# Six weight loads moved behind the first chunk's rows, with a counter of their own, at the head of stage three

## The chip, the cores and the metric

The kernel runs on one core of one Trainium2 chip. The metric is the device time of one execution in microseconds; lower is better.

## What is computed

A two-layer network on an input of 4 sequences × 1024 tokens × 256 features, in fp32. Layer 0 is an attention block with a small "quantum" feature score, followed by an integer-weight gated feed-forward; layer 1 is a gated linear recurrence with a feed-forward, followed by a mixture of eight experts. After each of the four parts stands a residual and a layer normalisation. The part that matters here is the end of the attention block and the feed-forward behind it:

```
attn = heads @ Wo + bo
x1   = layernorm(x + attn, g1, beta1)
qm   = (x1 @ W1 + b1) @ Wm + bm
qe   = tanh(qm) * cos(qm * pi / 4)
out  = layernorm(x1 + ((qe @ Wqo + bqo) @ W2 + b2), g2, beta2)
x    = layernorm(x + out)                       # then the gated feed-forward with int32 weights
```

## The kernel before

Each engine has a program of its own, and they meet only through counting semaphores. There are five stages: projections (one), scores and attention for 16 pairs of heads (two), the output projection, the two norms and the gated feed-forward (three), the recurrence (four) and the experts (five). Stage two ends with `meet`: each engine drains, adds one to a counter and waits until all five have done so. SP has waited before for the last attention rows to be in DRAM.

Stage three works on eight chunks of 512 tokens, two of them in flight. It begins with a prologue for chunk 0, written out by hand, in which the weights are folded as well, and goes on in a loop that prepares the next chunk while the current one is in the feed-forward. Per engine the prologue is:

- **SP** (lines 554 to 590): six loads of weights that stage three needs but that found no room during stage two: `wo` (the matrix Wo, 256 KB) and `bo_b`, `g1_b`, `be1_b`, `g2_b`, `be2_b` (five vectors, each spread over all 128 partitions, 128 KB each). Then `load3(0, 0)` and `load3(0, 1)`: the rows of chunk 0 and chunk 1, each of them four transfers of attention output (`att_pairs`, line 561) and one of the input x (line 563), counted in `c3_in[0]` and `c3_in[1]`. Then 41 loads for stage four (lines 578 to 586) and nine stores of zeros (lines 589, 590). SP issues strictly in this order.
- Ahead of the last pair of stage two SP has issued 25 other loads (lines 545 to 548): w1, w2, wm, wqo, the small biases and the three int32 matrices. They and the six late ones all add to one counter, `w3_in`.
- **POOL** (lines 698 to 709) fills four small tiles and one large one with constants (`memset`, one `iota`); the last memset, line 705, brings `prep_c` to 3. `pre_pool(0, 0)` then adds `bo_b` (line 721) and `be2_b` (line 723) to the chunk's x.
- **DVE** (lines 1440 to 1447) makes five semaphore increments, waits for `w3_in` and casts the three int32 matrices to fp32 (line 1447). `pre_dve_1(0, 0)` (lines 1492 to 1498) adds the result of the Wo product and normalises with `g1_b` and `be1_b`.
- **PE** waits for `w3_in` (line 1972) and `prep_c` (line 1973), turns w1 and wqo (lines 1976, 1978), waits until ACT has copied both (`prep_act`, lines 1018, 1019), then takes chunk 0: `pre_pe_1` turns its attention rows (line 2010), ACT copies them (line 1033), `pre_pe_2` multiplies by `wo` (line 2023). Then come `made_pe`, which folds the weights (lines 1984 to 1990), `pre_pe_3`, `weight_pe`, and so on up to line 2095.

The wait that the change takes apart, and what hangs on it:

```
W3_IN = 16 * (15 + 2 * FK)                                    # line 50: 31 loads, 16 each
dve.wait_ge(w3_in, W3_IN)                                     # line 1445, ahead of the casts
pe.wait_ge(w3_in, W3_IN)                                      # line 1972, ahead of turning w1
pe.wait_ge(prep_c, 3)                                         # line 1973
pe.wait_ge(prep_act, 2)                                       # line 2084, ahead of pre_pe_1(0, 0)
```

Of the kernel before, what the change touches and what calls it, by code (L numbers as in the profile page):

```python
# [12 lines left out]
P = 128  # L13
# [32 lines left out]
FF, FK, HID, HT = 1024, 8, 768, 6  # L46
LN_EPS = 1e-5
ROUND = 12582912.0
PI = 3.141592653589793
W3_IN = 16 * (15 + 2 * FK)  # L50
E, CAP = 8, 512
ROW = D + 1 + E
TOP_A, TOP_B = 13, 16
# [7 lines left out]
def now(per, n, k):  # L61

    return per * (n + 1) + k


def before(per, n, k):

    return per * n + k


def build_program(nc, t, out):
    ctx = ExitStack()
    with ctx:
        def sem(name):
            return ctx.enter_context(nc.semaphore(name))
# [7 lines left out]
        def bank(i, n=1):  # L83
            return banks[:, i * 512:(i + n) * 512]
# [26 lines left out]
        def take(n):  # L111
            nonlocal o
            o += n
            return fp(o - n, n)
# [60 lines left out]
        wo = take(KD * D).rearrange("p (k n) -> p k n", k=KD)  # L175
# [8 lines left out]
        bo_b, g1_b, be1_b, g2_b, be2_b = (take(D) for _ in range(5))  # L184
# [34 lines left out]
        rows = lambda w: w.rearrange("(k p) n -> p k n", p=P)  # L219
# [93 lines left out]
        c3_in = [sem("c3_in0"), sem("c3_in1")]  # L313
        x_out = [sem("x_out0"), sem("x_out1")]
        w3_in = sem("w3_in")
        prep_pe = sem("prep_pe")
        prep_act = sem("prep_act")
        prep_dve = sem("prep_dve")
# [130 lines left out]
        def _(sp):  # L449
# [101 lines left out]
            meet(sp, 1)  # L551


            for dst, src in ((wo, rows(t["L0_attn_Wo"])), (bo_b, t["L0_attn_bo"].partition_broadcast(P)),
                             (g1_b, t["L0_attn_g1"].partition_broadcast(P)), (be1_b, t["L0_attn_beta1"].partition_broadcast(P)),
                             (g2_b, t["L0_attn_g2"].partition_broadcast(P)), (be2_b, t["L0_attn_beta2"].partition_broadcast(P))):
                sp.dma_start(dst, src).then_inc(w3_in, 16)

            def load3(i, r):
                for hp in range(H // 2):  # L560
                    sp.dma_start(attc[r][:, :, hp * 64:(hp + 1) * 64],
                                 att_pairs[bass.ds(4 * i + hp, 1), r * CH:(r + 1) * CH, :].rearrange("o (j p) d -> p (o j) d", p=P)).then_inc(c3_in[r], 16)
                sp.dma_start(xc[r], x_tok[bass.ds(2 * i + r, 1)].rearrange("o p j n -> p (o j) n")).then_inc(c3_in[r], 16)
# [2 lines left out]
                sp.wait_ge(dve_out, now(5, n, 5))  # L566
                sp.dma_start(x_mid_c[bass.ds(n, 1)].rearrange("o p j n -> p (o j) n"), xo[r]).then_inc(x_out[r], 16)

            for r in range(2):
                load3(0, r)  # L570

            col = lambda w, k: w.rearrange("(k p) -> k p", p=P)[k].unsqueeze(1)
            for dst, src in ((in_w, rows(t["L1_attn_in_W"])), (dt_w, rows(t["L1_attn_dt_W"])), (b_w, rows(t["L1_attn_b_W"])),
# [90 lines left out]
        def _(pool):  # L664
# [49 lines left out]
            def power(done, out_, in_):  # L714
                pool.tensor_tensor(out_[:, 0:TPC], in_[:, 0:TPC], half[:, 0:TPC], ALU.pow).then_inc(done, 1)

            def pre_pool(i, r, beside=None):
                n = 2 * i + r
                pool.wait_ge(c3_in[r], C3_IN * (i + 1))
                pool.wait_ge(dve_pre, before(23, n, 1))  # L720
                pool.tensor_tensor(xbo, xc[r], wide(bo_b), ALU.add).then_inc(pool_pre, 1)
                pool.wait_ge(dve_pre, before(23, n, 19))
                pool.tensor_tensor(xb2, xc[r], wide(be2_b), ALU.add).then_inc(pool_pre, 1)
                for k in (4, 17, 22):
                    pool.wait_ge(dve_pre, now(23, n, k))
                    power(pool_pre, rstd, var)
                    if k == 4 and beside:
                        beside()

            def ffn_pool(i, r):  # L730
                n = 2 * i + r
                pool.wait_ge(dve_out, now(5, n, 4))
                power(pool_ffn, rstd_f, var_f)

            pre_pool(0, 0)
            with pool.Fori(0, B - 1) as i:
                for r in range(2):
# [112 lines left out]
            for e in range(E):  # L850
                r = e % 2
# [379 lines left out]
        def _(dve):  # L1231
# [211 lines left out]
            for r in range(2):  # L1443
                dve.sem_inc(x_out[r], 16)
            dve.wait_ge(w3_in, W3_IN)
            for w in range(3):
# [123 lines left out]

            dve.memset(qeT[0:NQ + 1], 1.0).then_inc(qe_one, 1)
            dve.wait_ge(qe_one, 1)
            for part in (pre_dve_1, pre_dve_2, pre_dve_3, pre_dve_4):
                part(0, 0)
            with dve.Fori(0, B - 1) as i:
# [179 lines left out]
            for e in range(E):  # L1755
                r = e % 2
# [39 lines left out]
        def _(pe):  # L1796
# [174 lines left out]
            pe.sem_inc(ffn_pe, 7)  # L1971
            pe.wait_ge(w3_in, W3_IN)
            pe.wait_ge(prep_c, 3)
# [6 lines left out]
            def made_pe():  # L1980
                pe.wait_ge(prep_act, 2)
                for m in range(KD):
                    for k in range(FK):
                        pe.matmul(bank(5)[:, m * NQ:(m + 1) * NQ], w1T[:, k, m * P:(m + 1) * P], wm[:, k, :], start=(k == 0), stop=(k == FK - 1))
                for k in range(FK):
                    pe.matmul(bank(5)[0:NQ, 2 * NQ:2 * NQ + 1], wm[:, k, :], b1c[:, k:k + 1], start=(k == 0), stop=False)
                pe.matmul(bank(5)[0:NQ, 2 * NQ:2 * NQ + 1], bm[0:1], ones[0:1, 0:1], start=False, stop=True)
                for k in range(FK):
                    pe.matmul(bank(6)[0:NQ + 1, 0:D], wqoT[:, k, :], w2[:, k, :], start=(k == 0), stop=False)
                pe.matmul(bank(6)[0:NQ + 1, 0:D], last_row[0:1], b2[0:1], start=False, stop=True).then_inc(prep_pe, 1)  # L1990
# [16 lines left out]
            def flip(dst, src, done):  # L2007
                for k in range(KD):
                    for j in range(TPC):
                        last = pe.transpose(dst[:, k * CH + j * P:k * CH + (j + 1) * P], src[:, j, k * P:(k + 1) * P], ident)  # L2010
                last.then_inc(done, 1)

            def pre_pe_1(i, r):
                n = 2 * i + r
                pe.wait_ge(c3_in[r], C3_IN * (i + 1))
                pe.wait_ge(dve_pre, before(23, n, 14))
                flip(bank(0, 2), attc[r], pre_pe)

            def pre_pe_2(i, r):
                pe.wait_ge(act_pre, now(5, 2 * i + r, 1))  # L2020
                for j in range(TPC):
                    for k in range(KD):
                        last = pe.matmul(bank(2, 2)[:, j * D:(j + 1) * D], aT[:, k, j * P:(j + 1) * P], wo[:, k, :],
                                         start=(k == 0), stop=(k == KD - 1))
                last.then_inc(pre_pe, 1)
# [57 lines left out]

            pe.wait_ge(prep_act, 2)
            pre_pe_1(0, 0)
            pre_pe_2(0, 0)
            made_pe()
            pre_pe_3(0, 0)
# [183 lines left out]
            for e in range(E):  # L2272
                r = e % 2
# [42 lines left out]
```

## Time and profile before

| | |
|---|---|
| device time, median of 3 runs | 2122.26 us (2121.04 to 2125.53) |
| the profiled execution | 2125.96 us, its span 2124.4 us |
| PE busy | 1804.0 us, 85% of the span |
| DVE, ACT, POOL busy | 66%, 53%, 16% |
| mean granted TensorE clock | 0.936 of full speed |

The profile is of one execution; its times are microseconds from the start of the span, and the head of stage three lies at 1010 to 1072. In a row "L1976" is line 1976 of the kernel. PE is TensorE's matmul side, and a transpose is a matmul there; "SPq" is the queue in which SP issues transfers, "POOLq" and "DVEq" are the engines' own instruction queues. In the chain of waits each piece is a start, a length, and the work or the queue that set the end at that time. In a view in order of time, the bracket at the end of a row gives how long the engine was idle before and what ended it.

### The profile page before, as it was taken

Reading aid. Unit: us, or ns where it says so; the run is one execution under the profiler, and the core shown is the slowest. Engines: PE = TensorE matmul, PEld = TensorE weight load, DVE = VectorE, ACT = ScalarE, POOL = GpSimd, SP = SyncE. Lnnn points to the kernel's source line nnn. Section 1 sums busy time; section 2 is a strip of 40 time slices with the busy share of each in tenths; the row PEclk is TensorE's granted clock in tenths of the full one; section 3 lists DMA queues with packets and bytes.
Section 4 is the critical chain, followed back from the end, with each engine's and each line's share of the span. In section 5 each row is a group of like instructions: output and inputs, shape, how many; then the busy total and the mean of one; then the engine's idle time right before and its main releaser. Section 6 shows DMA issues by size and latency. Waiting matters only on the chain.

```text
span 2124.4 us, 30005 instructions
## 1 busy us (share of the span) xinstructions
PE 1804.0 (85%) x8787; PEld 1052.4 (50%) x8787; DVE 1411.2 (66%) x2541; ACT 1121.9 (53%) x1626; POOL 334.6 (16%) x252
## 2 busy tenths in 40 slices
PE   8976999999999999998679999998979796639893
PEld 5652455555555555454445555555464654515551
DVE  5877988988998888895357776755466656311113
ACT  3557999999999999996211111132415051101113
POOL 0000000000000000000111211112324454322222
PEclk9996999999999999999689999999999897869997
DMA  5652222222222222232700110100010201214445
GB/s 145 170 161 72 68 70 73 70 68 68 66 66 67 66 66 67 66 97 60 226 21 11 52 49 18 50 11 0 30 40 30 71 18 57 67 59 100 105 103 169
DMA packets 157438, 152.62 MB, mean 72 GB/s; under 512 B 57096, under 2 KB 127616, under 8 KB 157381
## 3 DMA queue, kind: packets, MB, share of 16 engines
q1 hardware_dynamic: 144388, 134.65, 20.5%
q0 software_dynamic: 10240, 16.95, 3.6%
q10 hardware_dynamic: 2752, 0.34, 0.1%
q8 instruction: 27, 0.44, 0.1%
q14 instruction: 31, 0.25, 0.0%
HBM read 97.58 MB, written 54.44 MB: 72 GB/s over the span
## 4 chain that ended last, share of the span: by engine, by line
PE 42%; issue 23%; DVE 16%; ACT 9%; POOL 5%; SPq 2%; DMA 2%; POOLq 1%; DVEq 1%; ACTq 0%
PE banks L1949 7%; PE banks L1894 6%; PE banks L2284 5%; PE banks L2114 5%; DVE arena L1392 4%; DVE arena L1408 3%; ACT arena L974 3%; PE banks L1907 3%; PE banks L2290 3%; PE banks L1918 2%; PE banks L1929 1%; ACT arena L953 1%; PE banks L1826 1%; POOL x_by_expert L750 1%; PE banks L2167 1%
## 5 line engine op out<-in xcount | busy, mean ns | idle before, releaser
L1392 DVE SCALAR_TENSOR_TENSOR arena<-arena,banks 128x1024 f32<-128x1024 f32 x256 | 309.3, 1218 | 52.1 <-ACT arena L974 51.5
L1408 DVE CUSTOM_DVE_ANT_0 arena<-arena,banks 128x1024 f32<-128x1024 f32 x256 | 306.0, 1218 | 26.0 <-PE banks L1949 10.2
L988 ACT ACTIVATE arena<-arena 128x1024 f32<-128x1024 f32 x256 | 291.8, 1144 | 18.8 <-DVE arena L1408 17.1
L1894 PE MATMUL banks<-arena 128*128 128x128 f32 x2048 | 274.0, 277 | 12.7 <-ACT arena L953 6.6
L1949 PE MATMUL banks<-arena 128*128 128x512 bf16 x1024 | 259.1, 384 | 21.4 <-DVE arena L1408 12.3
L974 ACT ACTIVATE arena<-banks 128x1024 f32<-128x1024 f32 x256 | 263.4, 1035 | 18.7 <-PE banks L1929 17.8
L1894 PEld LDWEIGHTS banks<-arena 128*128 128x128 f32 x2048 | 225.5, 141 | 91.3 <-issue 74.5
L2114 PE MATMUL banks<-arena 128*128 128x512 f32 x448 | 205.2, 619 | 13.9 <-ACT arena L1097 7.2
L953 ACT ACTIVATE arena<-banks 128x512 f32<-128x512 f32 x336 | 193.6, 606 | 9.2 <-PE banks L1894 9.1
L2058 PE MATMUL banks<-arena 128*128 128x512 f32 x384 | 177.0, 612 | 8.7 <-DVE arena L1533 6.4
L1949 PEld LDWEIGHTS banks<-arena 128*128 128x128 bf16 x1024 | 85.4, 99 | 169.7 <-DVE arena L1408 78.0
L2114 PEld LDWEIGHTS banks<-arena 128*128 128x128 f32 x448 | 88.0, 198 | 126.9 <-issue 109.8
L1907 PE MATMUL banks<-arena 128*32 128x512 f32 x1024 | 136.2, 604 | 1.3 <-ACT arena L960 1.3
L1358 DVE COPY arena<-banks 128x512 f32<-128x512 f32 x176 | 118.0, 685 | 25.1 <-PE banks L1894 25.0
L1929 PE MATMUL banks<-arena 64*128 64x512 bf16 x512 | 103.1, 400 | 35.6 <-DVE arena L1392 30.3
L2058 PEld LDWEIGHTS banks<-arena 128*128 128x128 f32 x384 | 73.3, 196 | 97.8 <-issue 83.7
L2284 PE MATMUL banks<-arena 128*128 128x512 f32 x256 | 113.8, 603 | 8.9 <-ACT arena L1217 8.9
L683 POOL DMA_DIRECT2D arena<-v_pairs x16 | 14.4, 903 | 658.6 <-PE banks L1907 575.8
L1761 DVE TENSOR_TENSOR arena<-banks,arena 128x512 f32<-128x512 f32 x32 | 22.1, 691 | 139.2 <-ACT arena L1222 139.2
L1056 ACT ACTIVATE arena<-banks 128x512 f32<-128x512 f32 x48 | 28.5, 597 | 157.7 <-PE banks L2058 157.6
L1487 DVE TENSOR_SCALAR arena<-arena 128x256 f32<-128x256 f32 x160 | 77.4, 552 | 39.0 <-POOL arena L755 20.3
L2010 PE MATMUL banks<-arena 128*128 128x128 f32 x256 | 36.4, 295 | 66.3 <-issue 31.3
(229 smaller groups left out, 2550.7 us busy)
## 6 DMA issues: line engine op xcount, KB each, us to landing
arena<-in_L_attn_x SPq DMA_DIRECT2D x16, 512.0 KB, 4.9
arena<-q_planes SPq DMA_DIRECT2D x64, 128.0 KB
arena<-k_planes SPq DMA_DIRECT2D x64, 128.0 KB
q_planes<-arena SPq DMA_DIRECT2D x16, 384.0 KB, 3.0
k_planes<-arena SPq DMA_DIRECT2D x16, 384.0 KB, 4.3
arena<-fq_planes SPq DMA_DIRECT2D x128, 48.0 KB
arena<-q_planes SPq DMA_DIRECT2D x32, 192.0 KB
arena<-k_planes SPq DMA_DIRECT2D x32, 192.0 KB
```

What stands on the lines that cost most here:

```text
L953: act.activation(pT[k // 4 % 2][:, 4 * h:4 * h + 4, (k % 4) * P:(k % 4 + 1) * P], bank(4 + h).rearrange("p (t n) -> p t n", t=4), ACT.Copy ...
L974: act.activation(sn[u % 2], bank(2 * (u % 2), 2), ACT.Sin, scale=SIN_SCALE).then_inc(sin_made, 1)
L988: act.activation(logits[:, u, :], logits[:, u, :], ACT.Exp, scale=-1.0, bias=nmax[:, u:u + 1], accum_out=rsum[:, u:u + 1]).then_inc(exp_ma ...
L1392: dve.scalar_tensor_tensor(out=logits[:, u, :], in0=sn[u % 2], scalar=10.0, in1=bank(2 * (u % 2), 2), op0=ALU.add, op1=ALU.mult).then_inc( ...
L1408: dve.tensor_tensor_reduce(out=logits[:, u, :], in0=logits[:, u, :], in1=bank(2 * (u % 2), 2), scale=1.0, scalar=3.0e38, op0=ALU.add, op1= ...
L1894: last = pe.transpose(bank(4 + part)[:, j * P:(j + 1) * P], logits[:, k, c:c + P], ident)
L1907: last = pe.matmul(bank(6)[HD * j:HD * (j + 1), :], v_pair[:, tt, HD * (q // 2):HD * (q // 2 + 1)], pT[q % 2][:, tt, :], start=(tt < 4), s ...
L1929: last = pe.matmul(bank(2 * (u % 2) + c), fq[hh][64 * c:64 * c + 64, st * P:(st + 1) * P], fk[hh][64 * c:64 * c + 64, :], start=True, stop ...
L1949: last = pe.matmul(bank(2 * (u % 2) + c), qs[hh][:, a, st * P:(st + 1) * P], ks[hh][:, a, c * 512:(c + 1) * 512], start=(a == 0), stop=(a ...
L2058: last = pe.matmul(bank(at + 2 * (m % 2)), w[:, k, m * P:(m + 1) * P], xpT[r][:, k, :], start=(k == 0), stop=(k == KD - 1))
L2114: last = pe.matmul(bank(at + c), w[:, k, m * P:(m + 1) * P], src[:, k, c * CH:(c + 1) * CH], start=(k == 0), stop=(k == KD - 1))
L2284: last = pe.matmul(bank(at + 2 * (m % 2)), w[:, k, m * P:(m + 1) * P], XT[:, k, :], start=(k == 0), stop=(k == KD - 1))
```

## The change

`w3_in` counts only the 25 early loads, so PE's turning of w1 and DVE's casts wait for these alone. The six late loads add to a new counter, `late3_in`. SP issues the rows of chunk 0 first, then the six, then the rows of chunk 1. Three new waits for `late3_in` stand on POOL ahead of `pre_pool(0, 0)`, on DVE behind the casts and ahead of `pre_dve_1(0, 0)`, and on PE between `pre_pe_1(0, 0)` and `pre_pe_2(0, 0)`.

```diff
-W3_IN = 16 * (15 + 2 * FK)
+W3_IN, LATE3_IN = 16 * (9 + 2 * FK), 16 * 6
...
+        late3_in = sem("late3_in")
...
-            for dst, src in ((wo, rows(t["L0_attn_Wo"])), (bo_b, t["L0_attn_bo"].partition_broadcast(P)),
-                             (g1_b, t["L0_attn_g1"].partition_broadcast(P)), (be1_b, t["L0_attn_beta1"].partition_broadcast(P)),
-                             (g2_b, t["L0_attn_g2"].partition_broadcast(P)), (be2_b, t["L0_attn_beta2"].partition_broadcast(P))):
-                sp.dma_start(dst, src).then_inc(w3_in, 16)
-
             def load3(i, r):
...
-            for r in range(2):
-                load3(0, r)
+            load3(0, 0)
+            for dst, src in ((wo, rows(t["L0_attn_Wo"])), (bo_b, t["L0_attn_bo"].partition_broadcast(P)),
+                             (g1_b, t["L0_attn_g1"].partition_broadcast(P)), (be1_b, t["L0_attn_beta1"].partition_broadcast(P)),
+                             (g2_b, t["L0_attn_g2"].partition_broadcast(P)), (be2_b, t["L0_attn_beta2"].partition_broadcast(P))):
+                sp.dma_start(dst, src).then_inc(late3_in, 16)
+            load3(0, 1)
...
+            pool.wait_ge(late3_in, LATE3_IN)
             pre_pool(0, 0)
...
             dve.wait_ge(qe_one, 1)
+            dve.wait_ge(late3_in, LATE3_IN)
             for part in (pre_dve_1, pre_dve_2, pre_dve_3, pre_dve_4):
                 part(0, 0)
...
             pre_pe_1(0, 0)
+            pe.wait_ge(late3_in, LATE3_IN)
             pre_pe_2(0, 0)
```

## Rows read from the trace of the kernel before

**Rows 1.** The page, busy time of each engine over the span.
```profile
PE 1804.0 (85%) x8787; PEld 1052.4 (50%) x8787; DVE 1411.2 (66%) x2541; ACT 1121.9 (53%) x1626; POOL 334.6 (16%) x252
```

**Rows 2.** The chain of waits, 1007 to 1034: start, length, what it is.
```profile
1007.26 3.44 POOLq L420
...
1013.08 5.43 DMA arena<-in_L_attn_beta
...
1018.56 3.68 PE banks L1976 x16
...
1023.22 1.88 ACT arena L1018
...
1025.27 1.98 PE banks L2010 x8
...
1027.27 1.03 ACT arena L1033
...
1028.35 6.13 PE banks L2023 x16
```

**Rows 3.** In order of time, SP's issues: start, length, line, tile, count.
```profile
968.42 0.43 SPq L548 DMA_DIRECT2D arena<-in_L_attn_bqo  x1
1010.71 0.39 SPq L557 DMA_DIRECT2D arena<-in_L_attn_Wo  x1
...
1013.08 1.27 SPq L557 DMA_DIRECT2D arena<-in_L_attn_beta  x1
1014.39 2.09 SPq L561 DMA_DIRECT2D arena<-att_pairs  x4
```

**Rows 4.** In order of time, POOL, 1010 to 1025.
```profile
1010.97 0.98 POOL L700 MEMSET arena<- 128x1060 f32 x1
1012.03 0.14 POOL L703 IOTA arena<- 128x4 int32 x1
1012.11 0.10 POOL L705 MEMSET arena<- 128x1 f32 x1
1023.15 1.99 POOL L721 TENSOR_TENSOR arena<-arena 128x1024 f32<-128x1024 f32 x1 [10.94 <-DMA arena<-in_L_attn_x]
```

**Rows 5.** In order of time, DVE: the casts; line 1487 beside POOL, then alone.
```profile
1018.53 2.70 DVE L1447 CAST arena<-arena 128x1536 f32<-128x1536 int32 x3 [11.55 <-DMA arena<-in_L_attn_beta]
...
1067.20 2.00 DVE L1487 TENSOR_SCALAR arena<-arena 128x256 f32<-128x256 f32 x1 [1.20 <-POOL arena L715]
...
1392.44 1.38 DVE L1487 TENSOR_SCALAR arena<-arena 128x256 f32<-128x256 f32 x4 [1.19 <-POOL arena L715]
```

**Rows 6.** The chain of waits at 1355: two of DVE's semaphore increments.
```profile
1355.09 0.02 DVEq L1579
...
1355.19 0.02 DVEq L1580
```

**Rows 7.** In order of time, POOL beside line 1487 at 1067.
```profile
1067.06 1.99 POOL L721 TENSOR_TENSOR arena<-arena 128x1024 f32<-128x1024 f32 x1
1069.02 2.04 POOL L723 TENSOR_TENSOR arena<-arena 128x1024 f32<-128x1024 f32 x1
```

**Rows 8.** Line 563, all eight issues of x, from issue to landing.
```profile
DMA to landing us min/median/max: 4.2/4.9/6.6
```

**Rows 9.** Windows of the head: busy times, granted clock, DMA share, GB/s.
```profile
core 0: us, PE busy (x) PEld busy (x) DVE busy (x) ACT busy (x) POOL busy (x), PEclk, DMA share, GB/s
...
1032.00:1034.00 2.00, 2.00 (x8) 1.65 (x7) 0.00 (x0) 0.00 (x0) 0.00 (x0) 0.69 1.01 266
1034.00:1036.00 2.00, 2.00 (x19) 1.95 (x18) 1.39 (x2) 0.00 (x0) 0.00 (x0) 1.00 0.47 16
1036.00:1038.00 2.00, 2.00 (x15) 2.00 (x14) 1.79 (x9) 0.00 (x0) 0.00 (x0) 0.67 0.14 1
...
1044.00:1048.00 4.00, 4.00 (x29) 2.63 (x27) 0.00 (x0) 1.54 (x5) 0.00 (x0) 1.00 0.72 272
```

**Rows 10.** In order of time, PE: line 2023 in the loop's first step.
```profile
1079.93 3.62 PE L2023 MATMUL banks<-arena 128*128 128x256 f32 x16
```

## The prediction

> **What bounds the kernel now.** I first read the page: TensorE is busy for 85% of the span [rows 1], so most of the time is matmul work which this change does not touch. What it does touch is the head of stage three, so next I read the chain of waits there [rows 2]. All engines meet at 1010.70 (POOL's drain is last). From there the chain runs through SP's issues into one transfer: the last of six late weights (be2_b), issued at 1013.08, lands 5.43 us later, at 1018.51. Only then does PE turn w1 (line 1976, 1018.56), because the counter w3_in holds the 25 loads made ahead together with these six. The 25 were all issued by 968.85, some 42 us earlier [rows 3]; none of the six is an input of the turning. After it the chain is short and strictly serial: PE turns, ACT copies (1023.22, 1.88 us), PE turns chunk 0's attention rows (1025.27), ACT copies (1027.27), PE multiplies by Wo (line 2023, 1028.35). From the start of line 1976 to that of line 2023 are 9.79 us, and no transfer is in them: the chunk's own rows came in time, the last at 1023.15, when POOL's line 721 starts [rows 4]. From 1028.35 to the loop the chain has only PE, ACT, DVE and POOL work, each step waiting for the one before, so what line 2023 gains the whole rest gains.
>
> **The change part by part.**
>
> 1. The wait for six weights ahead of line 1976 goes. What is late next is prep_c: POOL's last memset (line 705) ends at 1012.21 [rows 4]. With the 0.04 us from release to start that the chain shows (1018.51 to 1018.56), PE could begin at 1012.25 in place of 1018.56: 6.31 us earlier.
>
> 2. DVE's three casts (line 1447) wait for the same counter and move as well. This is the cost. Now they run at 1018.53 for 2.70 us, 0.90 each [rows 5], when POOL has nothing to do. Released at the meeting, DVE first makes five semaphore increments; such increments stand 0.10 apart [rows 6], so the first cast comes at about 1011.2, in the middle of POOL's large memset (line 700, 1010.97 to 1011.95), and ahead of the iota (0.14 us) and the small memset (0.10 us) for which PE waits. Casts beside memsets stand nowhere in this trace. The nearest rows are at 1067: DVE's line 1487, SBUF to SBUF like the casts, needs 1.38 us for four when alone, and 2.00 us for the first one alone when POOL's line 721 had begun 0.14 us before [rows 5, 7]. It ends just after POOL's 1.99 us, and POOL's next operation then starts at once and takes 2.04. So one engine's operation shuts the other's out, and the two take turns. Carried over: memset until 1011.95, cast 0.90, iota 0.14, cast 0.90, memset 0.10, release 0.04: PE begins at 1014.03, which costs 1.78 of the 6.31. The bounds are 0 (memsets don't mind) and the whole 2.70 plus some 0.05 of restarting (all three casts first). I take 1.78, since the rows at 1067 show turns. That leaves 4.53 us.
>    The Trainium skill, SBUF — State Buffer, section "SBUF: two separate sides", speaks against the change here: VectorE in a two-port mode and GpSimd share a pair of ports by an exclusive lock, held for a whole instruction by whichever came first. The rows at 1067 agree. By the rule the memsets must be held up, and the gain cannot be the full 6.31; by those rows alone, in which POOL adds two tensors, a memset might still go free.
>
> 3. Chunk 0's five transfers now go first. Four issues took 2.09 us [rows 3], so the one for x goes out at 1012.84. Issue to landing for this line is 4.2 to 6.6 us [rows 8], so it lands at 1017.0 to 1019.4. PE needs it 6.71 us after its start, when ACT has copied w1T, so at 1020.74: hidden by 1.3 us at least. Without the collision of step 2 it would be needed at 1018.96, and the slow end would show by 0.5.
>
> 4. The six weights come behind them, before line 2023. In the old order the same eleven transfers had all landed by 1023.15 [rows 4]. For the other bound: the six took 7.80 us from first issue to last landing (1010.71 to 1018.51) [rows 2, 3]; started at 1013.25, that is 1021.05. They are needed at 1014.03 + 9.79 = 1023.82, so 0.7 to 2.8 us of cover, and I cost them at nothing. If the memsets go free the need is at 1022.04 and up to 1.1 us would show.
>
> 5. The three new waits. PE's stands between turning and multiplying, where it waits about 1.0 us for ACT's copy anyway; behind it is the whole prologue. DVE's stands after the casts, where DVE idles until line 2023 is done. POOL's holds line 721 (and 723, 2 us each) until at most 1023.15, and DVE wants their result only after line 2023, at about 1030. A semaphore instruction is 0.02 to 0.05 us: nothing.
>
> 6. SP issues as many transfers as before, so chunk 1's five and the stage four loads behind them keep their times; chunk 1 is first wanted at line 721 after 1062.
>
> 7. The TensorE clock. The granted clock rose from its lower level (0.5, 1.2 GHz) to 2.4 GHz at about 1033.2 (0.69 as a mean over 1032 to 1034), fell when the narrow matmuls after line 2023 came (0.67 in 1036 to 1038), and was full again by 1044 [rows 9]. The rise came 4.9 us into line 2023, whose 16 matmuls took 6.13 us here and 3.62 in the loop's first step [rows 2, 10]. Work that is moved can meet the rise earlier or later; I cost that at nothing and keep half of those 2.5 us, 1.3, on each side.
>
> Sum: 6.31 − 1.78 = 4.53 us. The profiled execution took 2125.96 us (span 2124.40), which would become 2121.43. It stands 3.70 above the median of the runs shown; I have no row that places this difference in this head, so I take the same step from the median: 2122.26 − 4.53 = 2117.7.
>
> **The rivals.**
>
> *POOL's memsets are not held up.* PE starts at 1012.25; the weights or ACT then release line 2023 between 1022.04 and 1023.19, say 1022.5: gain 5.8, 2116.4. For it: a memset reads nothing, and only POOL's two-input operations stand beside DVE's in the trace. Against it: the turns at 1067. Chance 0.20.
>
> *All three casts go first.* DVE has them back to back in its queue and the port pair does not pass to POOL between them: PE starts at 1011.95 + 2.70 + 0.35 = 1015.0, gain 3.55, 2118.7. For it: a cast follows a cast without a gap, three in 2.70 us [rows 5]. Against it: at 1067 the turn passed after each operation, though there POOL was first. Chance 0.18. By the Trainium skill's exclusive lock (the same page and section) this order is as possible as the forecast's.
>
> *The weights become the wait.* If the queue serves the six only after x has landed (1012.84 + 4.9 = 1017.74) and they then need their 7.80 us, they land at 1025.54, and line 2023 starts at 1025.6: gain 2.75, 2119.5. For it: the 256-byte pieces of att_pairs stand in front. Against it: the eleven had all landed by 1023.15 in the old order. Chance 0.13.
>
> *Slower.* PE's new wait in front of line 2023 is the place. SP has chunk 1's five transfers and 41 loads for stage four queued right behind the six; if these share the engines so evenly that the six end only with the burst, which runs until about 1034 (266 GB/s in 1032 to 1034, then 16) [rows 9], line 2023 starts at 1034.0 and not at 1028.35: 5.7 us late, 2128. It decides from 1028.35 on. Against it: in the old order the first six landed 4.6 us ahead of x behind them. Chance 0.04.
>
> *It does not do what it says.* If one of the 25 early loads were still out at 1010.7, nothing would move: 2122.3. With 42 us since the last issue, 0.03.
>
> **How the numbers follow.** The forecast has 0.42. Range: the quickest rival less the clock's 1.3 is 2115.1, the late weights plus 1.3 are 2120.8; with 0.4 on each side for the median of runs that spread over 4.5 us, 2114.7 to 2121.2. The slow rival and part of the idle one stay outside. A measurement of this kernel can tell about 0.2% from no change, here 4.24 us, and my forecast of 4.53 lies right at that line. So, with the clock either way, about 0.6 of the forecast counts as faster (0.25), 0.9 of the free memsets (0.18), 0.3 of the three casts first (0.06) and 0.1 of the late weights (0.02): 0.51. Slower gets 0.05, the rest, 0.44, is no change to be told.
>
> **What would show it.** In the changed profile line 1976 should start near 1014 after the same meeting, released by POOL's line 705 and not by a transfer; the iota or the last memset should stand late, between casts, or the first cast should last until line 700 ends. Line 2010 should be released by ACT, line 2023 by ACT and not by a DMA. Line 2023 should start about 13.1 us after the meeting (17.65 before), and the distance from there to the loop should be the old one but for the clock. A DMA as the releaser of line 2023 would be the third rival; memsets at their old times the first.

## The result and the profile after

| | before | after |
|---|---|---|
| device time, median of 7 runs each | 2122.6 us (2121.04 to 2128.7) | 2114.61 us (2112.8 to 2117.93) |
| ratio | | 0.9959, 95% interval 0.9947 to 0.9971 |
| the profiled execution | 2125.96 us | 2114.14 us, its span 2112.6 us |
| mean granted TensorE clock | 0.936 | 0.941 |

By the ratio, which is one of means, the change brings 8.7 us (6.2 to 11.2); the two medians differ by 8.0. The forecast was 4.53, and its range ended at 2114.7, just above the median that was measured.

Times in the head are counted here from SP's first issue behind the meeting (1010.71 before, 1009.94 after), since the spans don't begin alike. The chain of waits of the changed kernel, 1011 to 1028 (start, length, what it is), answers to [rows 2]:

```profile
1011.26 0.07 POOL arena L703
...
1011.34 0.73 POOL arena L705
...
1012.20 3.64 PE banks L1978 x16
...
1016.83 1.88 ACT arena L1019
...
1018.88 1.98 PE banks L2012 x8
...
1020.88 1.03 ACT arena L1034
...
1022.05 5.16 PE banks L2025 x16
```

There is no transfer in it any more. PE turns w1 (line 1978, the old 1976) 2.26 us behind SP's first issue; it was 7.85. The Wo product (line 2025, the old 2023) starts at 12.11; it was 17.63. So 5.52 us came out of the wait, one more than the forecast had. The reason is in the same profile in order of time, POOL and then DVE, against [rows 4, 5]:

```profile
1010.20 0.98 POOL L700 MEMSET arena<- 128x1060 f32 x1
1011.26 0.78 POOL L703 IOTA arena<- 128x4 int32 x1
1011.34 0.71 POOL L705 MEMSET arena<- 128x1 f32 x1
...
1010.46 3.27 DVE L1448 CAST arena<-arena 128x1536 f32<-128x1536 int32 x3 [4.24 <-POOLq L421]
```

The three casts take 3.27 us in place of 2.70, the iota 0.78 in place of 0.14, the last memset 0.71 in place of 0.10: the engines do stand in each other's way. The large memset keeps its 0.98, and the first cast, which starts during it, is the longest of the three. The iota and the small memset overlap, and they end at 1012.04 and 1012.05. They wait for the first cast and go together; the second cast, which ends at 1012.86, is not waited for. So no second turn is paid.

That leaves 8.7 − 5.5, some 3 us, to be found. In this profile they lie in two places behind the start of the Wo product. From there to the b2 matmul (now line 1992) are 14.39 us in place of 16.67, and from the loop's first ffn_up matmul to the turning for the router, the whole loop, 318.96 in place of 321.30. The b2 matmul, before and after:

```profile
1045.01 0.59 PE L1990 MATMUL banks<-arena 1*9 1x256 f32 x2
```
```profile
1036.44 0.59 PE L1992 MATMUL banks<-arena 1*9 1x256 f32 x2
```

Windows of the changed kernel (columns as in [rows 9]):

```profile
1022.00:1026.00 4.00, 3.95 (x12) 3.29 (x13) 0.00 (x0) 0.00 (x0) 3.35 (x2) 0.62 1.00 324
1026.00:1030.00 4.00, 4.00 (x34) 3.87 (x32) 2.55 (x5) 0.00 (x0) 0.00 (x0) 1.00 1.06 367
```

The clock rose from its lower level to the full one 3.0 us into the Wo product, whose 16 matmuls took 5.16 us, against 4.9 us into it and 6.13 before [rows 2]. In the loop the granted clock differs at one place. PE in order of time, first of the kernel before (a stretch not shown above), then of the changed one; the place is some 107 us into the loop:

```profile
1182.03 1.09 PE L2010 MATMUL banks<-arena 128*128 128x128 f32 x8 [1.98 <-DVE arena L1467]
1182.96 5.29 PE L2058 MATMUL banks<-arena 128*128 128x512 f32 x8
```
```profile
1173.57 1.09 PE L2012 MATMUL banks<-arena 128*128 128x128 f32 x8 [1.88 <-DVE arena L1468]
1174.50 3.60 PE L2060 MATMUL banks<-arena 128*128 128x512 f32 x8
```

Before, PE waited 0.10 us longer, and the eight matmuls behind took 5.29 us in place of 3.60: the granted clock fell to the lower level there. Windows of the same place show it, before and after:

```profile
1183.50:1186.50 3.00, 3.00 (x5) 1.19 (x4) 0.00 (x0) 0.68 (x1) 0.00 (x0) 0.50 0.06 22
```
```profile
1174.50:1177.50 3.00, 3.00 (x9) 1.33 (x8) 0.00 (x0) 1.02 (x1) 0.00 (x0) 1.00 0.27 95
```

The 0.10 us come from DVE, between the statistics and their aggregate in front of it (before, then after):

```profile
1175.88 1.06 DVE L1452 BATCH_NORM_STATS2 arena<-arena 128x6 f32<-128x256 f32 x3
1177.20 0.38 DVE L1456 BATCH_NORM_AGGREGATE arena<-arena 128x2 f32<-128x6 f32 x4 [0.27 <-DVE arena L1452]
```
```profile
1167.86 0.73 DVE L1453 BATCH_NORM_STATS2 arena<-arena 128x6 f32<-128x256 f32 x2
1168.74 0.38 DVE L1457 BATCH_NORM_AGGREGATE arena<-arena 128x2 f32<-128x6 f32 x4 [0.15 <-DVE arena L1453]
```

DVE sat idle for 0.27 us before and for 0.15 after, with the same instructions around the place. Below, this loss of DVE is called the gap, and a drop of the granted clock inside the loop a fall. (Every profile also has a drop 302 to 306 us into the loop; it isn't counted.) The diff touches nothing in the loop. So three questions go to the experiments: is the collision what it looks like, are both halves of the change needed, and does the loop's gain belong to the change or to this execution.

### The profile page after: what moved, and what is told of

It is laid out like the page before. It is cut to its first block, busy times and chain, and to the rows that moved or that the text cites. A ratio compares the mean times of both kernels' runs of the same rounds, so it can differ in the third digit from the quotient of the medians.

```text
span 2112.6 us, 29960 instructions
## 1 busy us (share of the span) xinstructions
PE 1791.1 (85%) x8740; PEld 1048.0 (50%) x8787; DVE 1411.6 (67%) x2541; ACT 1122.2 (53%) x1626; POOL 335.6 (16%) x252
## 4 chain that ended last, share of the span: by engine, by line
PE 42%; issue 23%; DVE 17%; ACT 9%; POOL 5%; SPq 2%; DMA 1%; POOLq 1%; DVEq 1%; ACTq 0%
PE banks L1951 7%; PE banks L1896 6%; PE banks L2287 5%; PE banks L2117 5%; DVE arena L1393 4%; DVE arena L1409 3%; PE banks L1909 3%; ACT arena L975 3%; PE banks L2293 3%; PE banks L1920 2%; PE banks L1931 1%; ACT arena L954 1%; POOL x_by_expert L751 1%; PE banks L2170 1%; PE banks L1828 1%
## 5 line engine op out<-in xcount | busy, mean ns | idle before, releaser
L1409 DVE CUSTOM_DVE_ANT_0 arena<-arena,banks 128x1024 f32<-128x1024 f32 x256 | 306.1, 1218 | 26.0 <-PE banks L1951 10.3
L975 ACT ACTIVATE arena<-banks 128x1024 f32<-128x1024 f32 x256 | 263.1, 1034 | 18.6 <-PE banks L1931 17.7
L1951 PE MATMUL banks<-arena 128*128 128x512 bf16 x977 | 248.3, 383 | 27.3 <-DVE arena L1409 12.5
```

The costliest lines, as they stand in the source:

```text
L975: act.activation(sn[u % 2], bank(2 * (u % 2), 2), ACT.Sin, scale=SIN_SCALE).then_inc(sin_made, 1)
L1409: dve.tensor_tensor_reduce(out=logits[:, u, :], in0=logits[:, u, :], in1=bank(2 * (u % 2), 2), scale=1.0, scalar=3.0e38, op0=ALU.add, op1= ...
L1951: last = pe.matmul(bank(2 * (u % 2) + c), qs[hh][:, a, st * P:(st + 1) * P], ks[hh][:, a, c * 512:(c + 1) * 512], start=(a == 0), stop=(a ...
```

## The experiments

The median of the kernel before, measured beside each, was 2126.1 us for the first four kernels, 2123.39 for the next four and 2120.73 for the last three; ratios are to it.

**The changed kernel again.**

> The changed kernel once more, for a second profile. Times of the head are counted from SP's first issue behind the meeting. In the first profile of the changed kernel line 1978 starts at 2.26 (7.85 before), line 2025 at 12.11 (17.64 before), and the loop's first ffn_up matmul (line 2060) at 56.87 (64.67 before): 5.6 us come from the wait and 2.2 more appear behind line 2025, where TensorE's clock rose 3.0 us into line 2025 instead of 4.9. Theory A (the 2.2 is luck of where the clock rises): 2.3 and 12.1 come again, the rest of the head from line 2025 to line 2060 comes out anywhere between 42 and 48 us (44.8 and 47.0 so far). Theory B (the earlier start makes the clock rise earlier): 44.8 again within 0.5. Time 2114.6, 0.4% below the kernel before.

2118.3 us, ratio 0.9959 (0.9944 to 0.9975). w1 is turned at 2.26 again and the loop takes 318.57, but the Wo product starts at 12.88 and the way from there to the b2 matmul takes 17.28 us, 2.9 more than in the first profile of the same program:

```profile
1024.08 6.71 PE L2025 MATMUL banks<-arena 128*128 128x256 f32 x16 [2.86 <-DMA arena<-in_L_attn_beta]
```

Two things are to be seen. The last late weight released the product, not ACT: PE was idle for 2.86 us in place of 1.21. And the 16 matmuls took 6.71 us. So the 2.3 us that the first profile gained behind the Wo product are not the program's; the start of w1 and the loop's time come out the same.

**The split without the order**: the six weights go first again, the counter stays split.

```
-            load3(0, 0)
...
                 sp.dma_start(dst, src).then_inc(late3_in, 16)
+            load3(0, 0)
             load3(0, 1)
```

> The counter is split and the three new waits stand, but SP issues the six weights ahead of the chunk's rows as in the kernel before. Theory (the order of the loads is needed as well): PE turns w1 at 2.3 as in the changed kernel, is ready for the chunk's rows at 9.0, but they land only at about 12.4 as in the kernel before, so line 2025 starts at 12.4 + 3.1 = 15.5 instead of 12.1; gain over the kernel before 2.1 us, so about 0.1%, not to be told from none. Rival (the split alone does it, the rows come early enough anyway): line 2025 at 12.1 and the full gain of 0.4%.

2120.7 us, ratio 0.9974 (0.9965 to 0.9983). w1 at 2.26, the Wo product at 15.70.

```profile
1023.15 1.94 PE L2012 MATMUL banks<-arena 128*128 128x128 f32 x8 [5.91 <-issue]
```

The view names no releaser, but only the chunk's rows are waited for there; x was issued at 1016.43 and it was 1023.15 when PE went on. The wait moves by one step: of the 5.52 us some 2 are left at the Wo product. The time fell by more, 5.5 us (3.6 to 7.4) where 2.1 was expected. Its loop took 318.13 us in place of before's 321.30; the experiments with DVE's instructions below look at that.

**The order without the split**: one counter again, the six weights behind chunk 0's rows.

```
-W3_IN, LATE3_IN = 16 * (9 + 2 * FK), 16 * 6
+W3_IN = 16 * (15 + 2 * FK)
-                sp.dma_start(dst, src).then_inc(late3_in, 16)
+                sp.dma_start(dst, src).then_inc(w3_in, 16)
-            pool.wait_ge(late3_in, LATE3_IN)
+            pool.wait_ge(w3_in, W3_IN)
-            dve.wait_ge(late3_in, LATE3_IN)
-            pe.wait_ge(late3_in, LATE3_IN)
```

> One counter for all 31 loads again, but SP issues chunk 0's rows ahead of the six weights, so PE and DVE wait for all eleven transfers (POOL waits for the counter too, ahead of its first addition). Theory: the weights land at 11.4 as in the changed kernel, line 1978 starts there (7.85 before), line 2025 9.8 later at 21.2 (17.64 before): 3.5 us slower than the kernel before, +0.17%. Rival (the new order lets the loads run faster as a whole, so the change needs no split): line 1978 at 8 or earlier and the time as before or faster.

2128.17 us, ratio 1.0012 (1.0003 to 1.0021): slower than before. w1 at 12.41, the Wo product at 21.29. The order by itself puts the Wo product 3.7 us later than in the first profile of before; on top of the split it is worth 2.8 to 3.6 there (15.70 against 12.88 and 12.11). So the order is worth something only with the split, and the split without it gets 2 of the 5.5 us at the Wo product. The casts now meet POOL's two adds (DVE, then POOL):

```profile
1023.68 6.30 DVE L1447 CAST arena<-arena 128x1536 f32<-128x1536 int32 x3 [16.11 <-DMA arena<-in_L_attn_beta]
...
1023.73 2.76 POOL L720 TENSOR_TENSOR arena<-arena 128x1024 f32<-128x1024 f32 x1 [10.95 <-DMA arena<-in_L_attn_beta]
1026.47 2.70 POOL L722 TENSOR_TENSOR arena<-arena 128x1024 f32<-128x1024 f32 x1
```

**The casts behind POOL's constants.**

```
             dve.wait_ge(w3_in, W3_IN)
+            dve.wait_ge(prep_c, 3)
```

> The changed kernel with one more wait: DVE casts only when POOL's last memset is done (prep_c at 3), so they no longer stand beside the memsets. Theory (iota and last memset, 0.78 and 0.71 us long in the changed kernel against 0.14 and 0.10 before, are held up by the first cast): they come back to 0.14 and 0.10, line 1978 starts 0.7 earlier, at 1.5; line 2025 gains at most 0.5 of it, since the last weight lands at 11.5; time 0 to 0.6 us below the changed kernel. Rival (they are late for another reason, such as POOL's own restart): memsets as long as in the changed kernel and line 1978 at 2.3 or, behind the casts, later.

2115.07 us, ratio 0.9951 (0.9937 to 0.9964).

```profile
1012.57 0.14 POOL L703 IOTA arena<- 128x4 int32 x1
1012.65 0.10 POOL L705 MEMSET arena<- 128x1 f32 x1
...
1012.89 3.65 PE L1979 MATMUL banks<-arena 128*128 128x128 f32 x16 [5.83 <-POOL arena L705]
...
1024.64 5.93 PE L2026 MATMUL banks<-arena 128*128 128x256 f32 x16 [3.09 <-DMA arena<-in_L_attn_beta]
```

The iota and the memset have their 0.14 and 0.10 back, and w1 is turned at 1.64. So the collision is shown, and its price: 2.26 − 1.64 = 0.62 us. The Trainium skill, SBUF — State Buffer, section "SBUF: two separate sides", has the pair of ports held for a whole instruction by whichever engine came first; the traces agree (0.78 and 0.71 us beside a cast, 0.14 and 0.10 without). But what was gained ahead of w1 is lost in front of the Wo product, which waits for the last weight and starts at 13.38.

**One instruction of DVE more, in the kernel before.** It raises a counter that nobody waits for.

```
             dve.wait_ge(qe_one, 1)
+            dve.sem_inc(passed, 1)
             for part in (pre_dve_1, pre_dve_2, pre_dve_3, pre_dve_4):
```

> The kernel before with one more semaphore increment in DVE's program, on a counter that nobody waits for in this stage, in the prologue of stage three; nothing else. In the profiles of the kernel before and of e3 DVE loses 0.1 us (0.4 the first time) between bn_stats and bn_aggr at one place of the loop body (at 10, 101 and 193 us behind the loop's first ffn_up matmul); PE then idles 1.98 instead of 1.88 us, the granted clock falls once at about 107, and the loop takes 321.3 and 320.8 us from that matmul to the router's transposes. In the four profiles whose DVE program has one or two instructions more, the place is gone or stands elsewhere, the clock does not fall there, and the loop takes 318.1 to 319.0. Theory (the change won about 2 us by this side effect of its DVE wait): the loop takes 318 to 319 us here as well, and the time is 2 us (0.1%) below the kernel before, without any gain in the head (line 1976 still at 7.85 behind the meeting). Rival (the loop's 2.5 us come from the change's loads, or from chance): 321 us, time as before.

2121.84 us, ratio 0.999 (0.998 to 0.9999): 2.1 us (0.2 to 4.2) for an instruction that computes nothing. PE at the place in the loop:

```profile
1179.00 1.09 PE L2011 MATMUL banks<-arena 128*128 128x128 f32 x8 [1.88 <-DVE arena L1467]
1179.93 3.60 PE L2059 MATMUL banks<-arena 128*128 128x512 f32 x8
```

The 0.10 us are gone, there is no fall, and the loop takes 318.07 us. Nothing was gained in the head's wait: PE turns w1 at 9.04.

**One instruction of DVE less, in the changed kernel**: its new wait is taken out. DVE's work there still comes behind POOL's and PE's, which wait.

```
             dve.wait_ge(qe_one, 1)
-            dve.wait_ge(late3_in, LATE3_IN)
```

> The changed kernel without DVE's own wait for the late weights, which PE's wait covers, since DVE waits for PE's product: DVE's program is again as long as in the kernel before. Theory of the side effect: the 0.1 us place is back in the loop, the clock falls at about 107, the loop takes 320.5 to 321.3 us, and the time is about 2 us above the changed kernel: 0.3% below the kernel before instead of 0.41. Rival (the loop's gain belongs to the loads): 318 to 319 us and 0.41%. The head as in the changed kernel: line 1978 at 2.26.

2116.28 us, ratio 0.9976 (0.9965 to 0.9986): of 8.7 us 5.1 are left (3.0 to 7.4).

```profile
1173.72 1.09 PE L2011 MATMUL banks<-arena 128*128 128x128 f32 x8 [1.99 <-DVE arena L1468]
1174.64 3.60 PE L2059 MATMUL banks<-arena 128*128 128x512 f32 x8
```

The 0.10 us are back as expected, but the clock did not fall behind them in this execution, and the loop takes 318.65 us where 320.5 to 321.3 were expected. So the program sets where DVE loses its tenth of a microsecond, and the execution whether a fall follows. Two more profiles were taken for this.

**The kernel before, a second time.**

> The kernel before, profiled a second time. Theory A (the place of the 0.1 us gap is fixed by the program; whether the granted clock falls there is a matter of the execution): DVE's 0.67 to 0.68 us from the last statistics to their aggregate stand at the same place again, and PE's idle time of 1.98 us about 106 us behind the loop's first ffn_up matmul; the clock may fall there (that step of the loop 47.0 us) or not (45.2). Theory B (the gap is a matter of the execution too): it is missing or elsewhere. By either, the first ffn_up matmul starts 62 to 67 us behind SP's first issue, since the distance from the Wo product to the b2 matmul spreads by some 2 us each way.

```profile
1183.45 1.09 PE L2010 MATMUL banks<-arena 128*128 128x128 f32 x8 [1.99 <-DVE arena L1467]
1184.38 3.60 PE L2058 MATMUL banks<-arena 128*128 128x512 f32 x8
```

2123.86 us. The gap is there, the fall is not; the loop takes 319.09. The late weights came later than in the first profile: w1 at 9.19, the Wo product at 18.98.

**The changed kernel without DVE's wait, a second time.**

> The changed kernel without DVE's new wait, profiled a second time. Theory A: PE's idle time of 1.98 us about 106 us behind the first ffn_up matmul and DVE's 0.67 to 0.68 us stand at the same place again, the turning of w1 starts at 2.26 us; whether the clock falls there is open (it did in the profile of before and of e3, not in that of e6). If it falls, the stretch from the first ffn_up matmul to the router's turning is near 320.8 us, if not near 318.5. Theory B: the gap is not there.

2120.01 us, the loop 321.42. The gap is at its place again, and this time the clock fell, at a wait of PE 90 us further on, which DVE's next loss of 0.1 us had made longer (1.94; 1.78 in the first profile of the changed kernel):

```profile
1266.09 1.85 PE L2011 MATMUL banks<-arena 128*128 128x128 f32 x8 [1.94 <-DVE arena L1468]
1267.74 4.56 PE L2059 MATMUL banks<-arena 128*128 128x512 f32 x8
```

Taken together: the five profiles of programs with the gap at this place (before twice, the order alone, the changed kernel less one twice) have loops of 321.30, 319.09, 320.81, 318.65 and 321.42 us, 320.3 in the mean, three of them with a fall. The four without the gap (the changed kernel twice, the split alone, before plus one) have 318.96, 318.57, 318.13 and 318.07, 318.4 in the mean, and none has one. The two sets overlap a little (318.65 against 318.96), so 1.9 us is an estimate from nine executions.

The gap itself is not a matter of the execution. In all five it comes back once in each of the three rounds of the loop, some 90 us apart, with 0.54 us of DVE's idle time the first time and 0.27 afterwards. In the four profiles of kernels in which DVE also waits for `prep_c` (the casts behind POOL's constants, and the three below that build on it) it stands some 45 us later in each round. Their loops took 318.24, 319.66, 318.83 and 319.58 us; the second and the last had a fall.

**A counter for Wo alone**, with the casts behind POOL's constants: the Wo product needs one of the six.

```
-                sp.dma_start(dst, src).then_inc(late3_in, 16)
+                sp.dma_start(dst, src).then_inc(wo_in if dst is wo else late3_in, 16)
-            pe.wait_ge(late3_in, LATE3_IN)
+            pe.wait_ge(wo_in, 16)
```

> A version meant to be faster: e4 (casts behind the memsets), and Wo, the first of the six, with a counter of its own, for which alone PE waits ahead of the Wo product; the five vectors are waited for by POOL and DVE only. In the profiles so far the last vector landed 11.4, 12.9 and 13.4 us behind the meeting, and twice it was the releaser of the product. Theory: PE turns w1 at 1.64, the product starts at 11.5, released by ACT and not by a transfer, so 0.6 to 1.9 us earlier than in the changed kernel; time 1 us below e4, about 0.5 to 0.55% below the kernel before. Rival (Wo itself lands as late as the vectors, as the queue serves all six together): the product at 12 to 13.4, released by the transfer, no gain over e4.

```profile
1019.75 5.69 PE L2027 MATMUL banks<-arena 128*128 128x256 f32 x16 [1.21 <-ACT arena L1035]
```

ACT is the releaser again, and the product starts at 10.59, 2.8 us ahead of where it stood with the six together. The time did not follow: 2113.99 us, ratio 0.9963 (0.9949 to 0.9977), no better than the 0.9951 of the run that it builds on. In its profile the loop had a fall, 286 us in, behind a wait of PE that is 2.04 us in the four kernels with DVE's wait for `prep_c` and 1.76 or 1.77 in the others.

**Fillers for the clock**: matmuls whose results nobody reads, two ahead of turning w1, two behind it, one behind the chunk's rows.

```
+            def fill(n):
+                for _ in range(n):
+                    pe.matmul(bank(7), ident, w1[:, 0, 0:CH], start=True, stop=True)
...
             pe.wait_ge(w3_in, W3_IN)
+            fill(2)
...
+            fill(2)
             pe.wait_ge(prep_act, 2)
             pre_pe_1(0, 0)
+            fill(1)
```

> e7 with five idle-time matmuls on PE (128x512, into a bank that nothing uses here; 0.43 us each at 2.4 GHz, 0.85 at 1.2): two ahead of turning w1, two while ACT copies w1T, one while ACT copies the chunk's rows; their results are not used. They keep PE busy through the gaps of the head. Theory (the head's remaining loss is the lower clock): the granted clock rises before the Wo product and not 3 to 6 us into it; the product's 16 matmuls take 3.6 us instead of 5.2 to 6.7; from the product to the end of the narrow matmuls (line of b2) 12 to 13 us instead of 13.3 to 17.3; 2 to 3 us below e7. Rival (the clock does not rise from so little, or the fillers delay PE where they end late): the product at 12 or later and no gain.

2112.14 us, ratio 0.9951 (0.9934 to 0.9968). The Wo product starts at 11.86 and runs at the full clock; from there to the b2 matmul are 12.93 us, the shortest of all. The median is 1.9 us under the run above, which the intervals can't tell from nothing. And the first two fillers kept w1 until 3.81: each is two records of the trace, so the two took 3.75 us at the lower clock, about twice what the expectation's 0.85 us for one allows.

```profile
1010.75 3.75 PE L1978 MATMUL banks<-arena 128*128 128x512 f32 x4 [4.46 <-POOLq L422]
1014.29 3.08 PE L1985 MATMUL banks<-arena 128*128 128x128 f32 x16
```

**The same without the two in front.**

> As e8, with the casts behind prep_c, a counter for Wo alone, and the fillers between the copies, but without the two fillers ahead of the turning of w1. Theory: these two delayed the turning to 3.81 us behind SP's first issue; without them it starts at 1.64 again, the Wo product at 10.0 to 10.8, and, if the two behind it are what raises the clock, the distance to the b2 matmul stays at 13 us, so that the first ffn_up matmul stands at about 54 us and the time is 1 to 2 us under that of e8's 0.9951, at 0.9942 to 0.9946. Rival: the two ahead were what raised the clock, the distance is 14.5 to 15 us as in e7, and the time is that of e7 or e8.

2111.16 us, ratio 0.9954 (0.9937 to 0.9972). PE, and then windows:

```profile
1012.31 3.64 PE L1984 MATMUL banks<-arena 128*128 128x128 f32 x16 [5.83 <-POOL arena L706]
...
1020.91 3.69 PE L2031 MATMUL banks<-arena 128*128 128x256 f32 x16 [0.35 <-ACT arena L1035]
```
```profile
1016.00:1020.00 4.00, 3.83 (x22) 2.24 (x22) 0.00 (x0) 2.25 (x3) 0.00 (x0) 1.00 0.95 230
1020.00:1026.00 6.00, 5.65 (x33) 4.71 (x31) 0.91 (x1) 0.77 (x1) 3.04 (x2) 1.00 1.07 244
```

w1 at 1.64, the Wo product at 10.25 and in 3.69 us, the b2 matmul 12.93 us behind it, the loop at 53.33: each as the theory had it, and 3.5 us ahead of the changed kernel's first profile. The ratio did not become the 0.9942 to 0.9946 that it was to be. It has the lowest median of all, but it cannot be told from the changed kernel (0.9959) by these intervals; the loop of its profile had a fall as well (319.58).

## Why the prediction was right or wrong

**Step 1, the wait removed: right.** Line 1978 (the old 1976) is released by line 705 and not by a transfer. Without the collision PE turns w1 at 1.64, where the step's 1012.25 means 1.54; the release took 0.14 us in place of 0.04. The old wait was taken from one profile, in which w1 was turned at 7.85; in two others with that wait it was at 9.19 and 9.04, so its end spreads by more than one us.

**Step 2, the collision: right in kind, but it failed in its size.** It took 1.78 us for two turns; the runs show 0.62. The short memset and the iota were not free, so the first rival falls, and the casts did not all go first, so the second falls. What the step had wrong is that the turn would pass after each POOL instruction, as it did for two long ones at 1067 [rows 5, 7]: here the iota and the memset waited for one cast and passed together. The term was 1.16 us too dear.

**Step 3, the chunk's rows: right.** Line 2012 is released by ACT, and the split alone shows what the order hides: 2.8 to 3.6 us.

**Step 4, the six weights: failed, the other way.** The step cost them at nothing, and the cover was not there. They landed, as POOL's line 721 shows, 11.5 to 13.4 us behind SP's first issue in the changed kernel, the one without DVE's wait and the one with the casts behind; the step had 10.3 to 12.4. The first of the six went out at 3.57 to 3.94, since one of the issues ahead took 1.4 to 1.8 us in place of 0.5, and not at 2.54; from there it took 7.9 to 9.5 us in place of 7.80. And the need came earlier, since step 2 was too dear. In four of these five profiles the last weight released the Wo product, which costs 0.8 to 1.9 us over ACT's 1.21 us of idle time. The third rival is right that the weights become the wait, but not in its price: the Wo product started at 12.11 to 13.38, not at 14.9. The fourth, slower, did not come; its burst never held the six so long. POOL's line 721 in the first and in the last of the five:

```profile
1021.40 2.00 POOL L721 TENSOR_TENSOR arena<-arena 128x1024 f32<-128x1024 f32 x1 [9.36 <-DMA arena<-in_L_attn_beta]
```
```profile
1024.67 1.99 POOL L721 TENSOR_TENSOR arena<-arena 128x1024 f32<-128x1024 f32 x1 [11.92 <-DMA arena<-in_L_attn_beta]
```

**Step 5, the three new waits: failed.** The step put them at nothing. PE's is the wait of step 4; POOL's and DVE's cost nothing that a trace shows. But DVE's wait is one more instruction ahead of the loop, and that moves the place where DVE loses 0.1 us, in front of a wait of PE at which the granted clock can fall. By the means of the profiles that is 320.3 − 318.4 = 1.9 us; one idle instruction in the kernel before brought 2.1 (0.2 to 4.2), and without the wait the change keeps 5.1 (3.0 to 7.4) of its 8.7. That the instruction moves the gap is shown by every profile; how much time that brings is known only roughly.

**Step 6, SP: nothing seen against it.** From the turning for the router, at the end of the loop, to the start of PE's longest wait behind it (31.3 us, ahead of the experts) are 462.1 us before and 461.0 after, and 460.8 and 462.3 in the second profiles of the two: no difference beyond that of one program.

**Step 7, the clock in the head: right to be kept out of the sum, a little too narrow in the range.** From the Wo product to the b2 matmul the two profiles of before took 16.67 and 17.09 us, the changed kernel 14.39 and 17.28, the same less one instruction 14.69 and 16.82. Before plus one, whose head is that of before, took 13.47. The step had 1.3 on each side, 2.6 in all; within one program it is up to 2.9, and with the same head 3.6.

**The sum.** The Wo product starts at 17.63, 18.98 and 17.94 in the three profiles with the old wait in the old order, at 12.11, 12.88, 12.58 and 12.88 in the four with the change's order and counters: 18.18 − 12.61 = 5.6 us in the mean. With the 1.9 of the loop that is 7.5, inside the 6.2 to 11.2 that were measured. The remaining 1.2 is within what the clock in the head does by chance; it isn't shown that it is that. So the way was forecast rightly and the size was not: the gain from the wait was one us short, and a second gain, which step 5 put at nothing, came on top. That the wait's gain was only one short is partly luck, since step 2 was too dear and step 4 too cheap.

Open: why DVE loses the 0.1 us at just this place, and why one instruction moves it. Nothing in the traces names what DVE waits for there.

## What to carry to other kernels

Ask of each wait on a shared counter which of its loads the waiting work reads, and change the counter and the order of issue together: here either half alone moved the wait on, or made it worse. When a wait goes, work out the next one with its spread over several executions, since a cover of one or two us is no cover if the landings spread by two. And a gain that is larger than the wait removed is a reason to look elsewhere in the trace, down to a tenth of a microsecond, before the change is credited with it: an instruction that does nothing, put at the same place in the old kernel, tells the two apart.

## What the runs showed of the hardware

- A queued iota and a memset of POOL, held up by one cast of DVE, passed together behind it (0.78 and 0.71 us); two long adds and three casts slowed each other instead (the casts 6.30 us in place of 2.70, the adds 2.76 and 2.70 in place of 1.99).
- DVE loses 0.1 us at a fixed place of the loop body, and one or two instructions more ahead of the loop remove it there or move it (13 profiles: five with the gap at the old place, four without it, four with it elsewhere). Behind a wait of PE that is 0.1 us longer (1.98 to 2.00 us in place of 1.88) the granted clock fell in two profiles (before, the order alone) and not in three; where it fell, a group of eight matmuls took 5.29 us in place of 3.60.
- Three matmuls without use, two and one put where PE would wait for ACT's copies, kept the granted clock at 1.00 through the Wo product, which then took 3.69 us in place of 5.16 to 6.71.
